# Order of the first loads, and the gates' sign and floor, in an adaLN block with attention and routed experts

**Trace summary.** One profiled execution on the slowest core, in us unless ns is written; L12 is line 12 of the kernel. 1 busy time (PEld: TensorE's weight loads), 2 busy tenths in 40 slices (PEclk: granted clock), 3 DMA queues, 4 the chain that ended last, 5 costly groups with the idle time before them and its releaser, 6 DMA issues.

```text
span 241.1 us, 5432 instructions
## 1 busy us (share of the span) xinstructions
PE 215.3 (89%) x1649; PEld 180.6 (75%) x1649; DVE 171.4 (71%) x599; ACT 119.2 (49%) x342; POOL 121.6 (50%) x158
## 2 busy tenths in 40 slices
PE   7579997969999999999999999979799999999920
PEld 5366675858978879878869799864489999997610
DVE  2376778699897897899997998877246666665430
ACT  2016564737538558467454471460166666664410
POOL 1325708054072277484571686746016666766560
PEclk9999999999999999999999999999999999999995
DMA  5897999999999202011011297324666776764210
GB/s 163 212 279 200 307 354 356 251 355 349 346 269 329 67 33 102 2 65 68 33 65 37 55 287 272 131 104 159 205 184 170 203 170 184 212 212 122 62 31 7
DMA packets 35544, 42.27 MB, mean 175 GB/s; under 512 B 4203, under 2 KB 30714, under 8 KB 35506
## 3 DMA queue, kind: packets, MB, share of 16 engines
q1 hardware_dynamic: 32042, 33.31, 47.9%
q0 software_dynamic: 3232, 8.41, 9.8%
q10 hardware_dynamic: 232, 0.11, 0.2%
HBM read 26.90 MB, written 16.23 MB: 179 GB/s over the span
## 4 chain that ended last, share of the span: by engine, by line
PE 68%; DVE 14%; issue 6%; POOL 2%; DMA 2%; SPq 2%; ACT 2%; ACTq 0%; POOLq 0%; DVEq 0%
PE bank L1098 12%; PE bank L907 10%; PE bank L858 7%; PE bank L930 6%; PE bank L1130 6%; PE bank L833 6%; PE bank L813 4%; PE bank L842 3%; DVE arena L1523 3%; PE bank L879 2%; PE bank L1106 2%; PE bank L822 2%; DMA tok<-in_L_attn_x 2%; DVE late L1510 2%; PE bank L1066 2%
## 5 line engine op out<-in xcount | busy, mean ns | idle before, releaser
L746 POOL DMA_INDIRECT out<-tok x37 | 36.4, 983 | 30.5 <-DVE tok L1771 16.4
L689 POOL DMA_INDIRECT sorted_rows<-tok,pos_all x32 | 32.1, 1002 | 11.1 <-issue 8.3
L1098 PE MATMUL bank<-tok,w_gu 128*128 128x128 f32 x256 | 33.9, 276 | 0.9 <-ACT tok L1404 0.9
L631 POOL TENSOR_SCALAR var_eps<-mean_var 128x4 f32<-128x4 f32 x16 | 3.6, 227 | 60.6 <-DVE mean_var L1436 56.2
L907 PE MATMUL bank<-late 128*128 128x256 f32 x128 | 32.6, 388 | 1.3 <-DVE arena L1523 1.3
L1760 DVE TENSOR_TENSOR tok<-tok,bank 128x256 f32<-128x256 f32 x37 | 15.6, 422 | 23.4 <-PE bank L1130 12.2
L1098 PEld LDWEIGHTS bank<-tok,w_gu 128*128 128x128 f32 x256 | 31.1, 192 | 1.3 <-ACT tok L1404 0.8
L907 PEld LDWEIGHTS bank<-late 128*128 128x128 f32 x128 | 22.0, 190 | 6.5 <-DVE arena L1523 3.1
L662 POOL TENSOR_TENSOR arena<-arena 128x512 f32<-128x512 f32 x16 | 20.2, 1272 | 7.4 <-DVE arena L1523 6.4
L833 PE MATMUL bank<-arena 128*128 128x128 f32 (+3 forms) x64 | 22.9, 442 | 0.6 <-ACT arena L1194 0.3
L858 PE MATMUL bank<-arena 128*128 128x128 f32 x160 | 22.6, 279 | 0.5 <-ACT arena L1212 0.5
(11 more groups left out here) (170 smaller groups left out, 459.1 us busy)
## 6 DMA issues: line engine op xcount, KB each, us to landing
sorted_rows<-w_gu SPq DMA_DIRECT2D x1, 6352.5 KB, 27.9
tok<-sorted_rows SPq DMA_DIRECT2D x32, 192.5 KB, 3.2
w_gu<-in_L_ffn_routed_gate_w SPq DMA_DIRECT2D x4, 1024.0 KB, 12.2
w_gu<-in_L_ffn_routed_up_w SPq DMA_DIRECT2D x4, 1024.0 KB, 11.7
tok<-in_L_attn_x SPq DMA_DIRECT2D x8, 256.0 KB, 4.6
tok<-gates SPq DMA_DIRECT2D x4, 512.0 KB, 5.9
sorted_rows<-sorted_rows SPq DMA_DIRECT2D x20, 48.1 KB
tok<-sorted_rows SPq DMA_DIRECT2D x20, 48.1 KB, 1.8
```

The costliest lines, as they stand in the source:

```text
L689: nc.gpsimd.indirect_dma_start(out=sorted_rows, out_offset=bass.IndirectOffsetOnAxis(ap=pos_all[:, b.k, j:j + 1], axis=0), in_=tok[:, b.k, ...
L746: nc.gpsimd.indirect_dma_start(out=out_rows, out_offset=bass.IndirectOffsetOnAxis(ap=rows_in[:, o.k % RING, C_NUM:C_NUM + 1].bitcast(I32), ...
L1098: last = nc.tensor.matmul(to[:, n * P:(n + 1) * P], w_gu[:, b.k, n * P:(n + 1) * P], rows_t[:, b.k % 2], start=True, stop=True)
```

**Timings so far.**

| what | value |
|---|---|
| time, median of 3 executions | 243.76 us (243.46 to 244.45) |
| the profiled execution's own time | 242.93 us |
| its span in the profile | 241.1 us |
| PE (TensorE) busy | 215.3 us, 89% of the span |
| DVE (VectorE) busy | 171.4 us, 71% |
| ACT (ScalarE) busy | 119.2 us, 49% |
| POOL (GpSimd) busy | 121.6 us, 50% |
| chain that ended last | PE 68%, DVE 14%, issue 6%, POOL, DMA, SPq, ACT 2% each |

**Reference program.**

```python
mod = (silu(c) @ wmod).reshape(8, 6, 1, 128)          # c (8, 128), wmod (128, 768)
sa, ca, ga, sb, cb, gb = (mod[:, n] for n in range(6))
ga = (2 * (ga >= 0) - 1) * maximum(abs(ga), 0.25)
gb = (2 * (gb >= 0) - 1) * maximum(abs(gb), 0.25)
h = layernorm(x) * (1 + ca) + sa                      # x (8, 512, 128)
x = x + ga * attention(h)     # w_q, w_k, w_v mix the 8 positions of each of 16 heads; rope; causal softmax over 128
h = layernorm(x) * (1 + cb) + sb
x = x + gb * (shared_swiglu(h) + routed_swiglu(h))    # top 1 of 32 experts, inner width 256
```

**Patch.** The load of `wmod` is split: the four column groups for shift and scale come first, the two for the gates later, with a semaphore of their own. The identity is loaded apart from the two other masks. x of batch 1 moves from behind the weight rows to the place after the identity. TensorE computes the gates' columns no longer with the others but ahead of the first projection, in place of two warming matmuls. VectorE makes sign and floor in four operations (was five), and GpSimd adds the two halves. ScalarE normalises batch 1 ahead of the gates' copies instead of in step 0.

```diff
 SyncE
             load_x(0)
-            sp.dma_start(wmod_sb[:, :], wmod).then_inc(s_cond, 16)
-            sp.dma_start(tab[:, 0:C_HEAD], table[:, 0:C_HEAD]).then_inc(s_table, 16)
+            halves_of = "k (h r) -> k h r"
+            wmod_parts, wmod_in = wmod_sb.rearrange(halves_of, h=2), wmod.rearrange(halves_of, h=2)
+            sp.dma_start(wmod_parts[:, :, 0:2 * D], wmod_in[:, :, 0:2 * D]).then_inc(s_cond, 16)
+            sp.dma_start(tab[:, C_ID:C_UP], table[:, C_ID:C_UP]).then_inc(s_ident, 16)
+            load_x(1)
             rows_2i = table.rearrange("(i two) n -> two i n", two=2)
-            sp.dma_start(tab[:, C_HEAD:C_COS], rows_2i[:, :, C_HEAD:C_COS]).then_inc(s_table, 16)
+            sp.dma_start(tab[:, C_HEAD:C_COS], rows_2i[:, :, C_HEAD:C_COS]).then_inc(s_head, 16)
             load_weight_rows(sp, 0)
-            load_x(1)
+            sp.dma_start(wmod_parts[:, :, 2 * D:3 * D], wmod_in[:, :, 2 * D:3 * D]).then_inc(s_cond_gates, 16)
+            sp.dma_start(tab[:, C_UP:C_HEAD], table[:, C_UP:C_HEAD]).then_inc(s_masks, 16)
             sp.dma_start(sel_sb, sel).then_inc(s_sel, 16)
 GpSimd
+            def gates_joined():
+                pool.wait_ge(g_step, 4)
+                nc.gpsimd.tensor_tensor(g_rows[:, :], g_over[:, :], g_under[:, :], ALU.add).then_inc(g_step, 1)
             def casts():
-                pool.wait_ge(s_table, 32)
+                pool.wait_ge(s_ident, 16)
+                pool.wait_ge(s_masks, 16)
...
                 if b.k == -1:
+                    gates_joined()
                     rotate(At(0), 0)
 TensorE
-            for n, part in enumerate((2, 5)):
-                last = nc.tensor.matmul(BY[0:NB, n * D:(n + 1) * D], c_silu[:, :], wmod_sb[:, part * D:(part + 1) * D],
-                                        start=True, stop=True)
             last.then_inc(mod_full, 1)
+            def gate_columns():
+                pe.wait_ge(s_cond_gates, 16)
+                for n, part in enumerate((2, 5)):
+                    last = nc.tensor.matmul(BY[0:NB, n * D:(n + 1) * D], c_silu[:, :], wmod_sb[:, part * D:(part + 1) * D],
+                                            start=True, stop=True)
+                last.then_inc(gate_full, 1)
...
                 if b.k == 0 and n == 0:
-                    keep_warm(WARM_AHEAD)
+                    gate_columns()
                     pe.wait_ge(w_made, 4)
...
-            pe.wait_ge(s_table, 32)
+            pe.wait_ge(s_ident, 16)
 ScalarE
             def gates_out():
+                normalise_first(At(1))
                 act.wait_ge(g_step, G_STEPS)
...
-                if b.k == 0:
-                    normalise_first(b + 1)
 VectorE
-                dve.wait_ge(s_table, 32)
+                dve.wait_ge(s_head, 16)
...
+                dve.wait_ge(gate_full, 1)
                 g = BY[0:NB, 0:2 * D]
-                V.tensor_scalar(g_sign[:, :], g, 0.0, 2.0, ALU.is_ge, ALU.mult).then_inc(g_step, 1)
-                V.tensor_copy(g_abs[:, :], g).then_inc(g_step, 1)
+                V.tensor_scalar(g_over[:, :], g, FLOOR, None, ALU.max).then_inc(g_step, 1)
+                V.tensor_scalar(g_under[:, :], g, -FLOOR, None, ALU.min).then_inc(g_step, 1)
+                dve.wait_ge(g_step, 1)
+                V.scalar_tensor_tensor(out=g_over[:, :], in0=g, scalar=0.0, in1=g_over[:, :], op0=ALU.is_ge, op1=ALU.mult
+                                       ).then_inc(g_step, 1)
                 dve.wait_ge(g_step, 2)
-                V.scalar_tensor_tensor(out=g_rows[:, :], in0=g_abs[:, :], scalar=-1.0, in1=g_abs[:, :],
-                                       op0=ALU.mult, op1=ALU.max).then_inc(g_step, 1)
-                dve.wait_ge(g_step, 3)
-                V.tensor_scalar(g_abs[:, :], g_rows[:, :], FLOOR, None, ALU.max).then_inc(g_step, 1)
-                dve.wait_ge(g_step, 4)
-                V.scalar_tensor_tensor(out=g_rows[:, :], in0=g_sign[:, :], scalar=1.0, in1=g_abs[:, :],
-                                       op0=ALU.subtract, op1=ALU.mult).then_inc(g_step, 1)
+                V.scalar_tensor_tensor(out=g_under[:, :], in0=g, scalar=0.0, in1=g_under[:, :], op0=ALU.is_lt, op1=ALU.mult
+                                       ).then_inc(g_step, 1)
```

More of the change, by code:

```diff
@@ L272, in block_program @@
         c_silu = sb("c_silu", [P, NB])
-        g_sign = sb("g_sign", [NB, 2 * D])
-        g_abs = sb("g_abs", [NB, 2 * D])
+        g_over = sb("g_over", [NB, 2 * D])
+        g_under = sb("g_under", [NB, 2 * D])
         g_rows = sb("g_rows", [NB, 2 * D])
@@ L324, in block_program @@
         out_rows = out.rearrange("b t d -> (b t) d")
-        s_table = sem("s_table")
+        s_ident = sem("s_ident")
+        s_head = sem("s_head")
+        s_masks = sem("s_masks")
         s_angles = sem("s_angles")
@@ L331, in block_program @@
         s_cond = sem("s_cond")
+        s_cond_gates = sem("s_cond_gates")
+        gate_full = sem("gate_full")
         s_sel = sem("s_sel")
@@ L771, in _ @@
                 if n >= 2:
-                    nc.tensor.matmul(BR[:, n * NB:(n + 1) * NB], of_part, c_silu[:, :], start=True, stop=True)
-            for n, part in enumerate((2, 5)):
-                last = nc.tensor.matmul(BY[0:NB, n * D:(n + 1) * D], c_silu[:, :], wmod_sb[:, part * D:(part + 1) * D],
-                                        start=True, stop=True)
+                    last = nc.tensor.matmul(BR[:, n * NB:(n + 1) * NB], of_part, c_silu[:, :], start=True, stop=True)
             last.then_inc(mod_full, 1)
+            def gate_columns():
[4 more added lines that the diff above has]
+                last.then_inc(gate_full, 1)
             def bank_for(kind, b):
```

**Predicted.** No engine was taken as the bound at the start, but a chain of waits led by x of batch 1's load. Gains of 2.7 + 0.7 - 0.4 = 3.0 us gave 240.8 us, range 239.3 to 242.6.

**After the run.** Change in run time: -1.3%.

The changed kernel takes 240.5 us (median of 4 executions, 239.61 to 242.37); the kernel before took 244.1 us beside it (median of 4). The ratio is 0.9871, 95% interval 0.9824 to 0.9918: faster by 0.8 to 1.8%. 240.8 us had been forecast, with a range of 239.3 to 242.6.

What follows compares the result with a forecast made beforehand.

Steps and rivals of the forecast that it cites:

- The load of x of batch 1 sets the start: First loads, SyncE: issued near 2.90 us instead of 5.67, 2.8 us earlier, x of batch 1 lands at 7.5 to 8.3.
- the sum had 2.7: VectorE, before the first projection: the normalising of batch 0 moves up by about 2.7 us, in a total of 3.0 us.
- The gates' matmuls in place of the two warming matmuls: TensorE before the first projection: the warming pair (1.71 us) gives way to gates' matmuls (1.02 us), gaining up to 0.7 us.
- a slower first projection: TensorE, first projection: it may run slower without the warming pair, so 0.4 us is taken off the gain.
- VectorE's four operations and GpSimd's sum stay off the path: Gates: VectorE's operations, one fewer, fit in before the projection's results; GpSimd's sum runs during VectorE's rotary products; no size given.
- Later loads don't collide: Later loads shift along; the feared opposite, late angles, masks or gate columns holding projection or rotary products, gives about 244.3 us.
- The lead is carried to the end: Whole kernel after the start: TensorE, 68% of the chain, carries the 3.0 us gain to the end.

Runs made afterwards that it cites:

- second profile: The changed kernel run once more with nothing altered: 240.9 us, ratio 0.9871 to the kernel before; its profiled execution took 241.7 us.
- the gates' part alone: Changed kernel with the kernel before's loads, keeping gates' matmuls for the warming pair, four VectorE operations, GpSimd's sum, ScalarE's earlier normalising of batch 1: 243.5 us, ratio 0.9997.

**Why the prediction was right.**

The main cause of the measured gain: VectorE runs its program in order, and it had the statistics of batch 1 ahead of the normalising of batch 0, which doesn't need them. Before, x of batch 1 landed at 10.6 us, and VectorE had waited 4.0 us for it while batch 0's own figures were ready at 8.2 us. The change brings x earlier in the queue; it lands at 7.6 us and the wait shrinks to 0.8 us (8.1 and 1.3 us in a second profile). Two runs show this from both sides. The kernel before with that one load moved took 240.98 us (243.78 beside it), and the whole change 240.9 beside the same runs. The kernel before with no load moved, but VectorE's statistics of batch 1 put behind the making of the q/k weights, took 240.58 us (243.86 beside it), ratio 0.9854, as much as the whole change (0.9871).

The prediction's steps:

- The load of x of batch 1 sets the start, and moves up by 2.8 us: right in kind. It was issued at 3.26 us, not 2.90, since the issues ahead of it took longer: 0.71 us instead of 0.51 for the split `wmod`, and 0.58 for the identity instead of 0.43 for the three masks. It landed at 7.6 and 8.1 us in the two profiles, inside the 7.5 to 8.3 forecast. The normalising of batch 0 moved up by 3.1 and 2.5 us; the sum had 2.7.
- The gates' matmuls in place of the two warming matmuls (filler that keeps TensorE busy) gain 0.7 us, less 0.4 for a slower first projection: 0.3 us in all. With the gates' part alone and all loads as before, the ratio was 0.9997 (0.9968 to 1.0027): no gain that can be measured, and 0.3 us lies inside the interval. In the traces, from the normalising of batch 0 to its first scores it was 9.85 us before, 9.62 with the gates' part alone, and 9.87 and 9.64 in the two profiles of the changed kernel: 0.2 us at best.
- VectorE's four operations and GpSimd's sum stay off the path: right in both profiles of the changed kernel. VectorE waited 0.78 us for the projection behind its operations, and the sum was ready 1.3 and 0.7 us ahead of its reader on TensorE. It ran ahead of VectorE's rotary products, not beside them. With five warming matmuls ahead instead of one, the first projection took 2.00 us, and there TensorE waited 0.45 us for the sum.
- Later loads don't collide: right. Nothing on the chain waits for angles, masks or the gates' columns.
- The lead is carried to the end: right up to the experts. From the first matmul of batch 1's projection to the matmuls that end the routing, it is 138.25 to 138.29 us in the kernel before, in the changed one (two profiles) and in four of the five other kernels. The fifth, the one with x put back behind the weight rows, has a stretch at clock 0.50 around 45 us and took 140.15. Behind the routing the expert stage waits for a load of sorted rows in some executions: in the four profiles that have it on the chain, the lead falls by 0.5 to 0.7 us up to GpSimd's last scatter; in the three others it changes by 0.2 us at most.

What was mis-sized is the clock. The prediction took 0.4 us for a slower first projection. That projection took 2.00 to 2.51 us in the three profiles with the warming pair ahead of it, and 2.91, 2.92, 3.58 and 3.79 us in the four that had the gates' matmuls there and no other warming. So 0.4 us is what two of them lost against the 2.51 of the kernel before, and the two that ran at the low clock almost throughout lost 1.1 and 1.3. What the sum did not have at all is a second stretch at the low clock: in the first profile of the changed kernel the granted clock was 0.50 from 19.0 to 22.4 us, and from the first scores to batch 1's projection it took 4.85 us, against 3.35 in the second profile, which lacks that stretch, and 3.35 before. That is 1.5 us lost in one execution and not in another; the lead at batch 1's projection was 1.5 us in the first profile and 2.75 in the second. The profiled execution with only VectorE's order changed had such a stretch too (18.4 to 21.8 us) and took 4.86 us there. So it is in part luck that the median came out within 0.3 us of the forecast. The Trainium skill, "TensorE: Matmul & The Clock Gate", section "What's actually happening", has the array throttled by default and released by activity; the slow first warming entries (4.46 us for 10, against 1.13 for 4 later) agree with that. The fall at 19 us came with TensorE busy throughout the 3 us ahead of it, and no run here explains it.

What stays open: what makes the clock fall in some executions and not in others, and why two profiles end 1 us apart from GpSimd's last scatter to the end (6.7 us in the kernel before, 7.8 in the second profile after). Five warming matmuls in the idle time instead of one brought the first projection to full pace but ran late themselves, and took 240.15 us, which cannot be told from the changed kernel. ScalarE's earlier normalising of batch 1 was not tried by itself; it was part of the run with the gates' part alone, which gained nothing.

**What to carry to other kernels.**

Where an engine waits long for a load, look first at whether the work behind the wait in its program needs that load; changing the order of the program brought as much here as hurrying the load, and it costs nothing on the queue. Early in a kernel, count the bytes ahead of the load that ends the wait: with x of batch 1 put back behind the weight rows in the changed kernel, 256 KB less stood ahead of it than in the kernel before, and it landed 1.5 us earlier, though it was issued 0.3 us later. And find the point from which all lags are constant (here the projection of the second batch): a change at the start can be judged there, ahead of the scatter of the later stages.

**What had not been expected of the hardware.**

- The granted clock's row reads 1.00 from the start of the kernel before, with 0.46 us for a 128x256 entry of the warming matmuls, and 0.28 us for the same entry once TensorE is warm. In the changed kernel the row and the durations agree from the first recorded change on (3.58 us at 0.50, 2.00 at 1.00 for the projection).
- The stretch at the low clock isn't bound to idle time. In the first profile of the changed kernel it began once 0.9 us into an idle stretch (8.7 us), and once behind 3 us of full work (19.0 us); in the second profile it began at 7.9 us, while matmuls ran.
- A `wmod` load of two column groups from each half of a row took 0.71 us to issue, against 0.51 for whole rows, and its 256 KB landed after 4.2 to 4.8 us in the four profiles that have it so, where the 384 KB of the kernel before took 3.9.
